# Setup of a modulated-convolution and FFN kernel: merged transfers, edges from blurred h, two-engine scalings, filler matmuls, a new order

**Trace summary.** One profiled execution on the slowest core, in us unless ns is written; L12 is line 12 of the kernel. 1 busy time (PEld: TensorE's weight loads), 2 busy tenths in 40 slices (PEclk: granted clock), 3 DMA queues, 4 the chain that ended last, 5 costly groups with the idle time before them and its releaser, 6 DMA issues.

```text
span 111.7 us, 1924 instructions; the slowest of 8 cores (110.0 to 111.7 us)
## 1 busy us (share of the span) xinstructions
PE 105.8 (95%) x691; PEld 100.0 (90%) x691; DVE 84.0 (75%) x197; ACT 57.8 (52%) x107; POOL 10.8 (10%) x36
## 2 busy tenths in 40 slices
PE   4979999999999999999999999999999999999990
PEld 4956858899988999999999999999999999999980
DVE  5373999999999999999999969999958503423301
ACT  5150488899899829974766534745544023000000
POOL 6001070001005000006300000200100000000000
PEclk9999999999999999999999999999999999999999
DMA  3898988999500500694000450000000130002311
GB/s 91 99 283 134 233 238 287 338 290 348 205 3 0 147 0 0 209 360 182 0 6 0 188 188 0 3 6 0 0 0 0 45 148 0 0 0 116 119 70 70
DMA packets 5496, 12.30 MB, mean 110 GB/s; under 512 B 592, under 2 KB 2896, under 8 KB 5488
## 3 DMA queue, kind: packets, MB, share of 16 engines
q1 hardware_dynamic: 5488, 12.19, 35.8%
HBM read 10.09 MB, written 2.10 MB: 109 GB/s over the span
## 4 chain that ended last, share of the span: by engine, by line
PE 77%; DVE 11%; DMA 5%; issue 3%; SPq 1%; DVEq 0%
PE f2B L1322 15%; PE f1B L1322 15%; PE f0B L1322 12%; PE yB L1293 8%; DMA X<-early 5%; PE qrB L1266 5%; PE h0B L1192 3%; PE qrB L1258 3%; PE tB L1306 3%; PE h0B L1293 2%; PE h1B L1293 2%; PE yB L1279 2%; DVE R L880 2%; DVE R L881 1%; PE h0B L1212 1%
## 5 line engine op out<-in xcount | busy, mean ns | idle before, releaser
L1322 PE MATMUL f2B<-WT,YT 128*128 128x384 f32 x96 | 18.5, 340 | 0.0
L1322 PE MATMUL f1B<-WT,YT 128*128 128x384 f32 x96 | 18.3, 339 | 0.0
L1322 PEld LDWEIGHTS f1B<-WT,YT 128*128 128x128 f32 x96 | 16.5, 188 | 0.0
L1322 PEld LDWEIGHTS f2B<-WT,YT 128*128 128x128 f32 x96 | 16.5, 188 | 0.0
L1322 PE MATMUL f0B<-WT,YT 128*128 128x292 f32 x96 | 14.2, 298 | 0.0
L1322 PEld LDWEIGHTS f0B<-WT,YT 128*128 128x128 f32 x96 | 13.5, 189 | 0.0
L899 DVE SCALAR_TENSOR_TENSOR Y<-yB,d_all,mid 128x510 f32<-128x510 f32 x8 | 6.0, 745 | 5.5 <-ACT mid L553 4.6
L1293 PE MATMUL yB<-G,RR 128*128 128x256 f32 x72 | 9.6, 282 | 0.0
L567 ACT ACTIVATE zT<-tB 96x128 fp32r<-96x128 f32 x4 | 1.1, 270 | 16.4 <-PE tB L1329 16.4
L1293 PEld LDWEIGHTS yB<-G,RR 128*128 128x128 f32 x72 | 9.0, 189 | 0.0
L408 POOL COPY Y<-y_fix 128x2 f32<-128x2 f32 x8 | 3.8, 489 | 39.7 <-PE tB L1306 30.4
(11 more groups left out here) (179 smaller groups left out, 204.7 us busy)
## 6 DMA issues: line engine op xcount, KB each, us to landing
rows<-x SPq DMA_DIRECT2D x4, 512.0 KB, 6.4
X<-early SPq DMA_DIRECT2D x3, 512.0 KB, 6.9
rows<-ffn_w SPq DMA_DIRECT2D x2, 768.0 KB, 13.1
stage<-ffn_w SPq DMA_DIRECT2D x2, 768.0 KB, 10.7
out<-rows SPq DMA_DIRECT2D x3, 512.0 KB, 2.7
stage<-ffn_w SPq DMA_DIRECT2D x2, 584.0 KB, 9.8
X<-early SPq DMA_DIRECT2D x2, 256.0 KB, 5.3
stage<-lora_b SPq DMA_DIRECT2D x1, 384.0 KB, 3.4
```

Of the source, the lines that this page charges most:

```text
L1322: mm = pe.matmul(fB[r][:, 0:n], YT[:, j % 2, w, c, :], WT[:, m, c, n0:n0 + n], start=(k == 0), stop=(k == FP - 1))
```

**Old kernel.**

| what | value |
|---|---|
| median of 3 runs (lowest to highest) | 113.28 us (112.08 to 113.65) |
| the profiled execution's own time | 113.49 us |
| its span, slowest core (core 3) | 111.7 us |
| spans of the 8 cores | 110.0 to 111.7 us |
| TensorE matmuls busy | 105.8 us, 95% |
| VectorE busy | 84.0 us, 75% |
| ScalarE busy | 57.8 us, 52% |
| GpSimd busy | 10.8 us, 10% |
| mean granted TensorE clock, every core | 1.000 |
| share of TensorE, VectorE, DMA in the chain that ended last | 77%, 11%, 5% |

**Reference program.**

```python
out = x                                        # x: 64 batches, 64 channels, 1024 times; style = cond_512
for i, typ in enumerate(('same', 'upsample', 'same', 'downsample')):
    s = style @ mod_w[i].T + mod_b[i]
    weight = SCALE * w[i] * s[:, None, :, None]
    demod = rsqrt(sum(weight * weight, axis=(2, 3)) + EPS)
    weight = weight * demod[:, :, None, None]
    # same:       conv(out, weight) + b
    # upsample:   blur(conv_transpose(out, weight, stride 2) + b, 2 * [1, 3, 3, 1] / 8, pad 1)
    # downsample: conv(blur(out, [1, 3, 3, 1] / 8, pad 2), weight, stride 2) + b
base = out @ W_up.T
top1 = argmax(out @ gate_w.T + expert_bias)
z = out @ lora_A[e].T;  d = z @ lora_B[e].T    # for each of 4 experts, rank 8
result = x + base + d[top1]
```

**Modification.** The first loads are merged and padded to all 128 partitions, with the tap rows and the edge tables laid out on the host in the form in which they are used, and a third set of taps has its own load. The edge chain no longer blurs weights on GpSimd and ScalarE: VectorE mixes neighbouring h columns instead, and edge_h and edge_u have two matmuls each where they had three. The scalings of T and Q for the first pair are done by ScalarE (a = 0) and VectorE (a = 1), with Q of the two batches in two banks. Fillers multiply a tile of ones that VectorE sets first, in place of the identity; three fillers are taken out and ten single ones put in. The modulation matmuls take 8 columns where they took 128. The order of steps on ScalarE, VectorE and TensorE is new throughout. The diff, cut to its core:

```diff
@@ sync @@
-            sp.wait_ge(dve_zeros, 1)
-            load_taps(1, 4, 3, l_w3)
+            load_taps(1, 3, l_w3)
             sp.dma_start(x_cols(0, 1)[:, 1:], early_rows["x_first1"]).then_inc(x0_landed[1], 16)
-            load_taps(0, 3, 4, l_w1)
-            sp.dma_start(w_edge[:], early_rows["conv_edge"]...).then_inc(l_ends, 16)
-            sp.dma_start(x_edge[:]..., early_rows["x_ends"]).then_inc(l_ends, 16)
+            sp.dma_start(edge_in[:], early_rows["edge_in"]).then_inc(l_ends, 16)
             sp.dma_start(stat32[:, Q_TAB:R_TAB, :], early_rows["q_tab"]...).then_inc(l_qtab, 16)
+            load_taps(0, 3, l_w1)
             load_x(1)
-            sp.dma_start(v_tab[:], early_rows["v_tab"]...).then_inc(l_vtab, 16)
+            sp.dma_start(late_in[:], early_rows["late_in"]).then_inc(l_late, 16)
+            load_taps(2, 4, l_ytaps)
@@ gpsimd @@
-            scale_edge_x()
-            blur_v1n()
-            y_table()
@@ scalar @@
-            h_table_hi()
             h_table0(0)
+            h_table_hi()
             h_table0(1)
...
             t_scale0(0)
-            t_scale0(1)
-            edge_taps()
@@ vector @@
+            nc.vector.memset(filler[:], 1.0).then_inc(filler_ready, 1)
             nc.vector.memset(warm[:], 1.0).then_inc(warm_ready, 1)
...
-            nc.vector.memset(taps[:], 0.0).then_inc(dve_zeros, 1)
+            for t in (taps[:, 0:2, 0:3, :], taps[:, 0:2, 7:TAP0, :], taps[:, 2, 2:4, :], taps[:, 2, 8:TAP0, :]):
+                ins = nc.vector.memset(t, 0.0)
+            ins.then_inc(dve_zeros, 1)
...
+            def scale_edge_x():
+                dve.wait_ge(l_ends, 16)
+                dve.wait_ge(s0_ready, 1)
+                nc.vector.tensor_tensor(xs_edge[:], x_edge, over(s0[:], EDGES * 7), ALU.mult).then_inc(xs_edge_ready, 1)
+            def t_scale0(a):
+                dve.wait_ge(t_taps_ready, 1)
+                dve.wait_ge(e3_ready, 1)
+                nc.vector.tensor_scalar(t0(a), flat(t_const[:]), col(E3, 0, a), None, ALU.mult).then_inc(t0_ready[a], 1)
+            def q_scale0(a):
+                dve.wait_ge(e2_ready, 1)
+                dve.wait_ge(q_psum, 1)
+                nc.vector.tensor_scalar(q0(a), q0P[a], col(E2, 0, a), None, ALU.mult).then_inc(q0_ready[a], 1)
+            def edge_h_mix():
+                sides = h_edge[:].rearrange("p (s t) b -> p s t b", s=EDGES)
+                here, following = sides[:, :, 0:5, :], sides[:, :, 1:6, :]
+                dve.wait_ge(he_scaled, 1)
+                nc.vector.scalar_tensor_tensor(h_mix[0:C], here[0:C], BLUR[1] / BLUR[0], following[0:C], ALU.mult, ALU.add)
+                nc.vector.scalar_tensor_tensor(h_mix[C:P], following[C:P], BLUR[1] / BLUR[0], here[C:P], ALU.mult, ALU.add).then_inc(he_ready, 1)
@@ vector, the order from 20 us on @@
-            ffn_lo(0, 0)
-            ffn_lo(0, 2)
-            split_x(1, 1)
...
             q_split(1, 1)
-            h_differences(0, 1)
+            h_differences(1, 0)
+            ffn_lo(0, 0)
             scale_t(2, 0)
@@ tensor @@
-                    pe.matmul(yB[:, 0:P], ident[:], ident[:], start=True, stop=True)
+                    pe.matmul(fB[2][:, 0:P], filler[:], filler[:], start=True, stop=True)
...
-                        mm = pe.matmul(sP[half:half + C, i, :], modwT[:, i, :], wide_cond, start=True, stop=True)
+                        mm = pe.matmul(sP[half:half + C, i, 0:B], modwT[:, i, :], condT, start=True, stop=True)
...
-                for k in range(K):
-                    mm = pe.matmul(heP, flat(w_edge[:, 2 * k:2 * k + 2, :]), ends[:, :, k:k + 5, :], start=(k == 0), stop=(k == K - 1))
+                pe.matmul(heP, h_tabs[:, 0, :], ends[:, :, 0:5, :], start=True, stop=False)
+                pe.matmul(heP, h_tabs[0:C, 1, :], ends[0:C, :, 2:7, :], start=False, stop=True).then_inc(he_psum, 1)
...
-                for k in range(3):
-                    mm = pe.matmul(ueP, flat(V1n[:, 2 * k:2 * k + 2, :]), ends[:, :, 2 - k:6 - k, :],
-                                   start=(k == 0), stop=(k == 2))
+                pe.matmul(ueP, u_tabs[:, 0, :], h_mix[:, :, 1:5, :], start=True, stop=False)
+                pe.matmul(ueP, u_tabs[:, 1, :], h_mix[:, :, 0:4, :], start=False, stop=True).then_inc(ue_psum, 1)
...
                 for t in range(2):
-                    mm = pe.matmul(qr[:, :, C * t:C * t + 3 * C], flat(stat32[:, Q_TAB + 2 * t:Q_TAB + 2 * t + 2, :]), T0[:, :, 0:3 * C],
-                                   start=(t == 0), stop=True, skip_group_check=True)
+                    for a in range(2):
+                        mm = pe.matmul(q0P[a][:, C * t:C * t + 3 * C], flat(stat32[:, Q_TAB + 2 * t:Q_TAB + 2 * t + 2, :]), t0(a),
+                                       start=(t == 0), stop=True, skip_group_check=True)
@@ tensor, the order @@
-            pe.wait_ge(ident_ready, 1)
+            pe.wait_ge(filler_ready, 1)
             keep_busy(5)
             first_modulation()
+            fill()
+            fill()
+            fill()
             modulations()
             conv_h0(0)
             demod()
-            keep_busy(3)
             conv_h0(1)
             edge_h()
+            fill()
             make_q0()
+            fill()
+            fill()
+            fill()
             edge_u()
             make_r0()
+            edge_v()
             conv_h(1, 0)
-            edge_v()
+            fill()
             make_q(1)
+            fill()
             edge_y()
             conv_y0(0)
+            fill()
             make_r(1)
             turn_y(0, 0)
             conv_y0(1)
+            make_q(2)
             conv_h(1, 1)
             turn_y(0, 1)
-            make_q(2)
             conv_y(1, 0)
             ffn(0, 0, 0, 6)
+            ffn(0, 1, 0, 6)
             ffn(0, 0, 6, 12)
...
```

More of the change, by code:

```diff
@@ L62, in adaln_ffn_kernel @@
     MOD_B, CONV_B, E_BIAS, MOD_W = B, B + L, B + 2 * L, B + 2 * L + E
+    EW = 2 * P + EDGES * 7 * B
+    LW = 5 * P
     early_rows = {}
     place = 0
[L65 to L70, removed]
+    for name, width in (("mods", MOD_W + L * C), ("h_tab", 4 * C), ("x_first0", S), ("conv_sq", L // 2 * K * C), ("taps1", (K + 1) * C),
+                        ("x_first1", S), ("edge_in", EW), ("q_tab", 4 * C), ("taps0", (K + 1) * C), ("x_pair1", 2 * S),
+                        ("late_in", LW), ("taps2", (K + 1) * C), ("x_pair2", 2 * S), ("x_pair3", 2 * S)):
+        early_rows[name] = early[place:place + P * width].rearrange("(p f) -> p f", p=P)
+        place += P * width
     assert C == 64 and P == 2 * C and T == 1024 and L == 4 and K == 3 and NW == 1060 and B % 2 == 0 and PAIRS >= 2
@@ L100, in adaln_ffn_kernel @@
         first_w = sb("first_w", [P, E])
-        warm = sb("warm", [P, 1])
+        warm = sb("warm", [P, 2])
+        filler = sb("filler", [P, P])
         stat = sb("stat", [P, 2, BLOCKS, C], F32R)
@@ L121, in adaln_ffn_kernel @@
             T0 = first("T0", [P, 2, 6 * C])
+            w_sq = T0[:, :, 3 * C:6 * C]
             Q0 = first("Q0", [P, 2, 4 * C])
             w2_sum = first("w2_sum", [P, L // 2, C])
-            w_sq = first("w_sq", [P, L // 2 * K, C])
-            tap_sum = first("tap_sum", [P, 4, C])
-            taps = first("taps", [P, 2, TAP0, C])
+            taps = first("taps", [P, 3, TAP0, C])
             R0 = first("R0", [P, 2, 12 * C])
@@ L200, in adaln_ffn_kernel @@
         he_psum, ue_psum, ve_psum, ye_psum = sems("he_psum ue_psum ve_psum ye_psum")
-        he_ready, ue_scaled, ue_biased, ue_ready = sems("he_ready ue_scaled ue_biased ue_ready")
+        he_scaled, he_ready, ue_scaled, ue_biased, ue_ready = sems("he_scaled he_ready ue_scaled ue_biased ue_ready")
         ve_scaled, ve_ready, ye_scaled, edges_ready = sems("ve_scaled ve_ready ye_scaled edges_ready")
         x_diff, hs_psum, h_mid, h_join, hs_tab = sems("x_diff hs_psum h_mid h_join hs_tab")
-        xs_hi, xs_lo, t_hi, t_lo, t0_ready, q0_ready = sems("xs_hi xs_lo t_hi t_lo t0_ready q0_ready")
+        xs_hi, xs_lo, t_hi, t_lo, t0_ready, q0_ready = *sems("xs_hi xs_lo t_hi t_lo"), *[[sem(f"{n}{a}") for a in range(2)] for n in ("t0_ready", "q0_ready")]
         h_psum, h_out, h_cols, h_diff, h_hi, h_lo = sems("h_psum h_out h_cols h_diff h_hi h_lo")
@@ L373, in _ @@
                                     base=0, pattern=[[-1, P]], channel_multiplier=1).then_inc(ident_ready, 1)
-            for t in (xs_edge[:], h_edge[:], u_edge[:], v_edge[:], h_col[:], H[:, :, OD:OD + 1], H[:, :, HW - 1:HW],
+            for t in (h_edge[:], u_edge[:], v_edge[:], h_col[:], H[:, :, OD:OD + 1], H[:, :, HW - 1:HW],
                       h_raw_cols(0, 0)[:, OD:OD + 1], h_raw_cols(0, 0)[:, HW - 1:HW],
@@ L583, in _ @@
             t_scale0(0)
-            t_scale0(1)
-            edge_taps()
             h_from_psum(0, 0)
+            qr_table_hi()
+            h_columns(0, 0)
+            q_scale0(0)
             split_x(1, 0)
[L588 to L591, removed]
             scale_t(1, 0)
+            h_from_psum(0, 1)
```

(154 more changed lines are left out.)

252 lines of the change are left out of this document (104 added, 148 removed).

**Outcome.** Change in run time: +1.8%.

The changed kernel took 114.81 us (median of 4 executions, 114.08 to 124.97) against 113.41 us (median of 4). These medians are 1.2% apart; the ratio used here is 1.0176, with a 95% interval of 1.0108 to 1.0244. The prediction was 112.4 us with a range that ended at 114.2 us. In the longest execution the clock of a whole die was lowered: counts leave such executions out, and the ratios leave out also those over 1.5% above the fastest of the same kernel, which in the kernel before were 20 of 78, all of them with a core that ended late, so the ratios lean a little high.

A forecast was written before the change was run, and what follows sets the result against it. The prediction took TensorE to bound the kernel: about -0.9 us from a faster first convolution, with the dense stretch's +1.0, -0.55 and -0.5 us cancelling, gave 112.4 us, range 110.9 to 114.2 us.

The forecast's parts named there:

- only empties time before that landing: Before the first convolution's x lands: fillers 0.6 us earlier and 16 narrower modulation matmuls were to gain no time themselves.
- three new fillers ahead of those matmuls: Between the two modulation steps: even odds of bringing the slowest core up early, worth 1.8 us, so about -0.9 us.
- The dense stretch: TensorE after the first convolution, hardly ever idle: filler cost against cheaper edge steps and vanished waits, said to cancel.
- four more fillers: In the dense stretch, three fillers go and seven come, at 0.26 us each: +1.0 us.
- cheaper edges: In the dense stretch, two edge steps fall from six to four instructions each, four times 0.14 us: -0.55 us.
- two waits: TensorE's idle 0.26 us for the blurred edge weights and 0.25 us for R may vanish: -0.5 us.
- The prediction's way to a slower kernel: TensorE waits for VectorE by its added 1.2 us, on top of the net filler work: about 115.0 us.

**Why the prediction was wrong.**

**The main cause.** Before the change, eight modulation matmuls of 128 columns ran ahead of the first convolution; the change makes them 8 columns wide. With that, TensorE more often still runs the first convolution at the lower of its two clock levels, 1.2 GHz, to judge by its duration: 3.5 to 3.8 us in place of 2.0 us, and such a core ends about 1.7 us later. Taken back alone in the changed kernel, the line made all eight first convolutions take 2.0 us and brought the ratio from 1.0176, which rests on three executions, to 1.0071. With the closing order of before in the changed kernel, taking the line back as well brought the median from 114.00 to 113.09 us, the slow first convolutions from five of eight to none, and the cores that ended later than 111.5 us from 35 to 1 of 80. Put alone into the kernel before, it made six of eight first convolutions slow where two had been, and the share of cores that ended at 111.0 us or later rose from 80 of 624 to 45 of 72. The time rose less clearly there (ratio 1.0078, 1.0020 to 1.0136), for a mere repetition of the kernel before gave 1.0042.

**Why a share of the cores becomes the time.** The slowest of eight cores counts. In the kernel before 13 of 100 cores ended late, at 111.0 us or later, so 29 of 78 executions had none and took 112.3 us (median), and the others 113.7 us. In the changed kernel 9 of 24 cores were late, and with the old closing order in it 39 of 80; none of these 13 executions was without one. The prediction read two slow cores in one profile as a matter of chance that the change could only improve.

**The step that failed first** was that narrowing the modulation matmuls "only empties time before that landing". The time was empty indeed: with the narrow matmuls alone in the kernel before, 0.97 us of work took the place of 1.92 us, and TensorE waited 0.8 to 1.6 us for x or for the h table. But the emptied time was paid back as clock. The prediction gave three new fillers ahead of those matmuls even odds of making the slowest core fast, worth 0.9 us; for the change as a whole that had the wrong sign: with both in, three of eight cores were slow, where two had been. The reason given, that gaps in TensorE's work leave it at the lower level, was not enough either: on core 0 of the changed kernel TensorE worked without a recorded wait from 1.06 us to the first convolution, and that still took 3.78 us. The size of the effect on one core was right: 1.8 us were forecast, and the convolution took 3.78 us in place of 2.00 us. The Trainium skill describes, in "TensorE: Matmul & The Clock Gate", section "What's actually happening", a gate that lets all or half of the clock pulses through, by how busy the array has been of late. The two durations of the convolution, 1.89 to 1, agree with such a gate.

**The dense stretch was said to cancel**: TensorE's work behind the first convolution, four more fillers (+1.0 us) against cheaper edges (-0.55 us) and two waits (-0.5 us). It grew by 0.5 us, from 98.0 to 98.5 us on slow cores. The sum failed in the waits: the 0.51 us of before were to vanish, and 1.0 us stood there after, four waits of 0.2 to 0.3 us, three of them for VectorE (an outermost edge column, R, a weight split). The fillers cost less than forecast: the seven held the queue for 1.47 us and the three of before for 0.77 us, +0.7 us. Nor did taking them out shorten the stretch: without all ten it took 98.50 to 99.25 us on slow cores, with waits, most of them for VectorE, in their place. About 0.4 us of the 0.5 us came back through an earlier start of the first convolution. The prediction's way to a slower kernel, TensorE waiting for VectorE for 1.2 us more, came near the measured time with its 115.0 us by luck, for its sum is not what happened: the stretch grew by 0.5 us in all.

**The closing order was not looked at.** The three last stores follow each other faster now: the low-rank matmuls ahead of them stand at 105.1, 107.3 and 108.5 us, where they stood at 104.0, 105.2 and 108.5 us. With this order in the changed kernel and its variants, 7 of 32 profiled cores took 3.9 to 4.6 us from the last matmul to the end, in place of 2.9 us; with the old order none of 24. Wide modulation matmuls and the old closing order together brought the changed kernel to a ratio of 1.0035 (0.9991 to 1.0078), from 1.0071 with the wide matmuls alone; these intervals overlap, but nine of the ten executions with the wide matmuls alone took 113.6 us or more, and one of the ten with both did. So a share of about 0.4% or more is likely and not settled, as the two were measured at different times. In the kernel before, with the last two stores brought as close but the first of the three left early, all eight tails stayed at 2.9 to 3.1 us. Why the close stores lengthen some tails stays open.

**What the change does gain** was missed as well. In the kernel before, TensorE waits for Q later in the setup: 0.24 to 1.17 us in 9 of 16 core traces. In none of 56 core traces of the changed kernel and its variants does such a wait stand, not even in the eight without fillers, so it is not the fillers that end it; Q scaled on two engines and the new order were not tested apart. On cores with a slow first convolution TensorE needed 5.6 us from its end to the matmuls that make R from Q, where it had needed 6.5 to 6.6 us, so this part of the stretch is about 1.0 us shorter, and what follows it about 1.5 us longer. A wait for Q can also cost clock: with only the closing order changed in the kernel before, one core waited 1.08 us, the granted clock was then 0.50 from 16 to 18 us, and ten matmuls took 4.08 us and not 2.40 us. How often this happens is not shown. Of the kernel before 44 of 624 cores had a mean clock of 0.982 to 0.985, which fits such a fall, but a core with a mean clock of 0.982 in the kernel before with narrow modulation matmuls had its fall from 8 to 11 us, in the opening, after a wait of 1.56 us for x. Mean clocks under 0.99 came on 7 of 376 cores of the changed kernel and its variants with fillers behind the first convolution, none of them on the 80 with wide modulation matmuls and the old closing, and on 4 of 80 without fillers.

**What to carry to other kernels.**

Work that TensorE does ahead of a long wait is not free to remove, even if it is wasteful: see from the duration of the first long matmuls, core by core, whether the clock is up, and cut the columns only where it is. When the time is that of the slowest of several cores, count over several executions how many end late, as one profile can't tell 13 in 100 from 40 in 100. Before a filler is charged to the sum, look at what the next instruction waits for: a filler inside a wait costs nothing, and without it the wait is simply seen.

**What the runs showed of the hardware.**

The granted clock in the records is no proof of speed: it reads 1.00 from 6.65 to 10.40 us on core 2 of the changed kernel, in which the first convolution took 3.78 us, while it reads 0.50 in the stretch of another core in which ten later matmuls took 4.08 us and not 2.40 us. The Trainium skill warns in "TensorE: Matmul & The Clock Gate", section "Seeing it yourself", that recorded clock events have been unreliable on this chip. The first of these readings bears that out, and durations of equal matmuls were the safer measure here. The busy share did not tell the two cases apart either: from 4 to 7 us TensorE was busy for 3.00 of 3 us both on core 0 of the changed kernel (first convolution 3.78 us) and on core 0 with wide modulation matmuls (2.00 us).

A shorter wait than another can cost clock where that one did not: the granted clock fell to 0.50 behind a wait of 1.08 us for Q, and stayed at 1.00 behind waits of 1.17 and 1.34 us at the same place on other cores. The length of the wait alone did not decide it.

A core that is early in the setup can lose it again to a transfer: squaring the weights began at 8.3 to 8.6 us on three of eight cores with the old opening of TensorE in the changed kernel and on one of eight without the fillers, but at 8.0 us or sooner on 16 of 16 cores of before, and TensorE then waited up to 1.74 us. Which part of the new load order does this was not isolated. Shorter waits at the same place came without a late transfer: on core 6 of the changed kernel squaring began at 6.83 us, but VectorE, whose steps are in a new order, began the last sum of the squares at 8.38 us, and TensorE waited 0.62 us. So part of what a faster opening gains is lost in waiting for VectorE.
